# The last experts of a two-layer block: rows normed and turned two experts ahead of their products

### What is the reference?

```python
def _L1_ffn_ref(x, wg, W, b):
    C = T // Ee                                   # 512 rows an expert
    ...
    exp_in = jnp.einsum('tec,th->ech', dispatch, xt)
    exp_out = jnp.einsum('ech,efh->ecf', exp_in, W) + b[:, None, :]
    out = jnp.einsum('tec,ecf->tf', combine, exp_out)
    return out.reshape(Bb, Ss, Hh)
...
x = x + jnp.tanh(g_ffn[1]) * _L1_ffn_ref(_layernorm(x, axis=-1), L1_ffn_wg, L1_ffn_W, L1_ffn_b)
```

### What was edited?

Rows are normed and turned two experts ahead of their products, with four buffers of normed rows in place of three and three of turned rows in place of two. Waits that guard the buffers move by one expert accordingly. For expert 1, TensorE does both halves of a later expert's transposes behind each pair, to get the second expert of lead; ScalarE norms the whole of expert 3 in one go.

```diff
-    rows, xn = [sb(f"g_rows{i}", [P, ST, ROW1]) for i in range(EXPERTS)], [sb(f"g_xn{i}", [P, ST, D]) for i in range(3)]
-    rT = two("g_rT", [P, HALVES, CAP])
+    rows, xn = [sb(f"g_rows{i}", [P, ST, ROW1]) for i in range(EXPERTS)], [sb(f"g_xn{i}", [P, ST, D]) for i in range(4)]
+    rT = [sb(f"g_rT{i}", [P, HALVES, CAP]) for i in range(3)]
...
-            if e >= 3:
-                act.wait_ge(t_ps, ST if e == 3 else turned(e - 3, 1))
+            if e >= 4:
+                act.wait_ge(t_ps, ST if e == 4 else turned(e - 4, 1))
...
         def turned_out(e, j):
             act.wait_ge(t_ps, turned(e, j))
-            if e >= 2:
-                act.wait_ge(y_ps, (e - 2) * ST + 2 * j + 2)
+            if e >= 3:
+                act.wait_ge(y_ps, (e - 3) * ST + 2 * j + 2)
...
         norm(1, 2, ST)
-        for e in range(1, EXPERTS):
+        turned_out(1, 0)
+        norm(2, 0, 2)
+        turned_out(1, 1)
+        norm(2, 2, ST)
+        norm(3, 0, ST)
+        for e in range(2, EXPERTS):
             for j in range(2):
                 turned_out(e, j)
-                if e + 1 < EXPERTS:
-                    norm(e + 1, 2 * j, 2 * j + 2)
+                if e + 2 < EXPERTS:
+                    norm(e + 2, 2 * j, 2 * j + 2)
...
         turn(1, 0)
         product_of_first(3)
         turn(1, 1)
-        for e in range(1, EXPERTS):
-            pair(e, 0)
-            if e + 1 < EXPERTS:
-                turn(e + 1, 0)
-            pair(e, 1)
-            if e + 1 < EXPERTS:
-                turn(e + 1, 1)
+        pair(1, 0)
+        turn(2, 0)
+        turn(2, 1)
+        pair(1, 1)
+        turn(3, 0)
+        turn(3, 1)
+        for e in range(2, EXPERTS):
+            for j in range(2):
+                pair(e, j)
+                if e + 2 < EXPERTS:
+                    turn(e + 2, j)
```

More of the change, by code:

```diff
@@ L2355, in norm @@
                 act.wait_ge(xn_s, ST + first)
-            if e >= 3:
-                act.wait_ge(t_ps, ST if e == 3 else turned(e - 3, 1))
+            if e >= 4:
+                act.wait_ge(t_ps, ST if e == 4 else turned(e - 4, 1))
             for c in range(first, end):
-                nc.scalar.activation(xn[e % 3][:, c, :], rows[e][:, c, 0:D], ACT.Identity, bias=rows[e][:, c, D:D + 1],
+                nc.scalar.activation(xn[e % 4][:, c, :], rows[e][:, c, 0:D], ACT.Identity, bias=rows[e][:, c, D:D + 1],
                                      scale=rows[e][:, c, D + 1:D + 2]).then_inc(xn_s, 1)
@@ L2363, in turned_out @@
             act.wait_ge(t_ps, turned(e, j))
-            if e >= 2:
-                act.wait_ge(y_ps, (e - 2) * ST + 2 * j + 2)
-            nc.scalar.activation(rT[e % 2][:, :, 2 * j * P:2 * (j + 1) * P], ps[e % 2 * 2 + j][:].rearrange("p (h t) -> p h t", h=HALVES),
+            if e >= 3:
+                act.wait_ge(y_ps, (e - 3) * ST + 2 * j + 2)
+            nc.scalar.activation(rT[e % 3][:, :, 2 * j * P:2 * (j + 1) * P], ps[e % 2 * 2 + j][:].rearrange("p (h t) -> p h t", h=HALVES),
                                  ACT.Copy).then_inc(rT_s, 1)
@@ L2441, in product @@
             for h in range(HALVES):
-                ins = nc.tensor.matmul(place(e, c), rT[e % 2][:, h, c * P:(c + 1) * P],
+                ins = nc.tensor.matmul(place(e, c), rT[e % 3][:, h, c * P:(c + 1) * P],
                                        w[e][:, h, :], start=(h == 0), stop=(h == HALVES - 1))
@@ L2456, in turn @@
                 for c in (2 * j, 2 * j + 1):
-                    ins = nc.tensor.transpose(ps[e % 2 * 2 + j][:, (2 * h + c % 2) * P:(2 * h + c % 2 + 1) * P], xn[e % 3][:, c, h * P:(h + 1) * P],
+                    ins = nc.tensor.transpose(ps[e % 2 * 2 + j][:, (2 * h + c % 2) * P:(2 * h + c % 2 + 1) * P], xn[e % 4][:, c, h * P:(h + 1) * P],
                                               S["ident"][:])
```

### What did one profiled run look like?

How to read it: one execution, slowest core, us unless ns; L and a number is a source line. 1 busy time by engine, 2 the same in 40 slices (tenths; PEclk the granted TensorE clock), 3 DMA queues, 4 the chain that set the end, 5 groups by cost and what they waited for, 6 DMA issues and landing times.

```text
span 740.1 us, 15120 instructions
## 1 busy us (share of the span) xinstructions
PE 669.4 (90%) x5465; PEld 477.4 (65%) x5465; DVE 421.7 (57%) x1302; ACT 329.0 (44%) x703; POOL 260.6 (35%) x377
## 2 busy tenths in 40 slices
PE   6999998999999995868999999999899999994991
PEld 4566664666666663656666665657778888882781
DVE  5653747688888856792122222111668888774572
ACT  2334342788888872544122222220545555520560
POOL 4100101344444422015554445233201333354375
PEclk9999999899999997999999999999999999997896
DMA  8649981577777228943362894323513473121942
GB/s 269 216 152 235 245 225 58 82 146 148 147 154 145 67 87 217 99 136 83 59 154 45 221 301 92 68 28 64 194 58 115 143 241 128 63 87 68 289 163 82
DMA packets 105073, 103.14 MB, mean 139 GB/s; under 512 B 22134, under 2 KB 95353, under 8 KB 104996
## 3 DMA queue, kind: packets, MB, share of 16 engines
q1 hardware_dynamic: 95784, 85.72, 44.4%
q0 software_dynamic: 9216, 16.46, 10.1%
HBM read 60.15 MB, written 42.25 MB: 138 GB/s over the span
## 4 chain that ended last, share of the span: by engine, by line
PE 48%; DVE 5%; issue 3%; DMA 2%; POOL 2%; ACT 1%; POOLq 0%; SPq 0%; DVEq 0%; ACTq 0%
PE pc L1574 10%; PE pc L1551 8%; PE pc L2442 4%; PE pc L960 3%; PE pc L2137 3%; PE pc L2130 3%; PE pc L2175 2%; PE pc L2128 2%; PE pc L1527 2%; PE pc L1570 1%; PE pc L2097 1%; PE pc L2197 1%; PE pc L1539 1%; PE pc L1554 1%; DVE d_stats L1863 1%
## 5 line engine op out<-in xcount | busy, mean ns | idle before, releaser
L624 ACT ACTIVATE probs<-pb,b_key_cols 128x512 f32<-128x512 f32 x128 | 91.8, 765 | 6.9 <-PE pb L794 6.7
L490 DVE TENSOR_REDUCE neg_max<-pb 128x4 f32<-128x512 f32 x128 | 81.2, 676 | 4.4 <-PE pb L774 3.7
L1397 POOL DMA_INDIRECT scratch_resid<-y,k_idx x32 | 54.7, 1709 | 82.0 <-DVE y L1459 81.4
L1574 PE MATMUL pc<-w_dn,mid 128*128 128x256 f32 x320 | 73.3, 384 | 0.0
L1502 ACT ACTIVATE mid<-pc,b_up 128x512 f32<-128x512 f32 x35 | 24.1, 687 | 109.7 <-PE pc L1551 109.7
L1574 PEld LDWEIGHTS pc<-w_dn,mid 128*128 128x128 f32 x320 | 59.5, 190 | 12.7 <-issue 5.3
L1551 PE MATMUL pc<-gT,w_up 128*128 128x512 f32 x140 | 61.2, 592 | 0.0
L1459 DVE TENSOR_SCALAR y<-pc,gate 128x256 f32<-128x256 f32 x32 | 15.5, 484 | 65.5 <-PE pc L1574 47.3
L1388 POOL DMA_INDIRECT rows<-scratch_rows,k_idx x32 | 31.2, 976 | 56.7 <-DVE k_idx L1255 44.3
L1551 PEld LDWEIGHTS pc<-gT,w_up 128*128 128x128 f32 x140 | 26.6, 190 | 30.5 <-issue 30.1
L807 PE MATMUL pb<-probs,v_wide 128*32 128x128 f32 x1024 | 42.8, 284 | 0.3
(11 more groups left out here) (360 smaller groups left out, 1465.9 us busy)
## 6 DMA issues: line engine op xcount, KB each, us to landing
qs<-scratch_qparts SPq DMA_DIRECT2D x48, 128.0 KB, 4.3
ks<-scratch_kparts SPq DMA_DIRECT2D x48, 128.0 KB
w_dn<-in_W_down SPq DMA_DIRECT2D x8, 640.0 KB
scratch_slots<-s_zero SPq DMA_DIRECT2D x1, 4160.0 KB, 21.1
c_in<-in_ctx SPq DMA_DIRECT2D x8, 512.0 KB, 6.3
s_x<-in_x SPq DMA_DIRECT2D x8, 512.0 KB, 6.9
scratch_ctxT<-cT SPq DMA_DIRECT2D x8, 512.0 KB, 6.3
scratch_resid<-s_x SPq DMA_DIRECT2D x16, 256.0 KB, 4.1
```

The source lines that it names most:

```text
L490: V.tensor_reduce(neg_max[:, h:h + 4], ps_s[b][:].rearrange("p (h k) -> p h k", h=4), AX.X, ALU.max, negate=True).then_inc(max_s, 1)
L624: A.activation(probs[2 * u + b][:], ps_st[b][:].rearrange("p (h q) -> p h q", h=4), ACT.Exp, bias=key_cols[:, 1, t:t + 1], scale=key_cols[ ...
L1397: pool.indirect_dma_start(out=T["resid"], out_offset=bass.IndirectOffsetOnAxis(ap=S["idx"][:, e, c:c + 1], axis=0), in_=y[e % 2][:, c, :], ...
L1574: ins = nc.tensor.matmul(here(c), mid[e % 2][m][:, c * P:(c + 1) * P], w_dn[e % 2][:, m, :], start=False, stop=(m == MT - 2))
```

### What were the times without the change?

| | before |
|---|---|
| median of 3 runs | 741.13 us (738.89 to 741.79) |
| profiled execution | 741.77 us, span 740.1 us |
| PE busy | 669.4 us (90%) |
| DVE busy | 421.7 us (57%) |
| ACT busy | 329.0 us (44%) |
| POOL busy | 260.6 us (35%) |
| scatters of the result (L2344) | 32, 982 ns each |

### What was expected?

GpSimd's scatter issue was taken to bound the last stage: 699.37 + 28 x 1.28 = 735.2 us for its end, with nothing added by the reordering. Predicted 741.1 us, range 739.2 to 742.8 us.

### What happened to the run time?

The kernel needs nearly the same time, 0.21% more.

| | before | changed |
|---|---|---|
| median of 36 runs | 740.21 us | 741.61 us |
| ratio | | 1.0021 (95% interval 1.0013 to 1.0029) |
| profiled execution | 741.77 us, span 740.1 us | 741.44 us, span 739.6 us |
| first load's issue to last scatter's issue, final stage | 734.16 - 686.23 = 47.93 us | 733.75 - 684.29 = 49.46 us |
| first scatter's issue to last | 40.69 us | 42.03 us |

The changed kernel is 0.21% slower, which is 1.6 us of 740.21 (1.0 to 2.1 us). The spans of the two profiled executions don't show the loss, since the one of the changed kernel came to its final stage 1.94 us sooner. Over the six profiled executions of this document the first load was issued anywhere from 680.38 to 686.23 us, so that start moves by more than the effect.

The account below looks back on a forecast made before the run.

Parts of the forecast that it names:

- strongest slower case: Last stage: ScalarE waits for rows of experts 4 and 5, holding expert 2's second half; 743.6 us; slower by over 0.5%: 0.04.
- the lead of finished results over GpSimd: Last stage: PE's stall costs time only past its lead over GpSimd; passing it by 2.5 us gives 743.6 us.
- GpSimd sets the end: Last stage: 32 scatters, one each 1.28 us, 5.1 us an expert against PE's 4.33; issues end at 735.2 us whatever PE does.
- the slack of a scatter: Scatter at 701.92 us: result ready at about 700.65 us; coming 0.44 us later still leaves 0.8 us.
- the shift of 0.44 us: Products of expert 1's second pair start one group of transposes, 0.44 us, later; claimed to hold up no scatter.
- the order's own shift: Expert 2's products start two groups of transposes, 0.87 us, later; its first scatter's result moves from some 702.8 to 703.7 us.
- how long the wait would be: ScalarE wants rows of experts 4 and 5 at about 700.5 us; loads taking up to 9.4 us land by 702.1 at worst.
- The rivals: Named with the experiments, without chances: TensorE's new order (products one and two transpose groups later), and the moved buffers in SBUF.

### Why was the prediction wrong?

The prediction was no change, 741.1 us. The measured 741.61 us lies inside its range of 739.2 to 742.8 us, but the kernel did become slower, by 0.21% (1.0013 to 1.0029), about 1.5 us. The prediction named the way in which this came about, ScalarE waiting for the loads of experts 4 and 5, as its strongest slower case (743.6 us). Its sum put that wait at nothing: a stall of TensorE was to cost time only where it passed the lead of finished results over GpSimd, and the prediction never worked out that lead for the scatter concerned. That is the step that failed; three errors in it are told below.

**The main cause.** Rows normed two experts ahead make ScalarE want expert 4's rows 2.5 us earlier: the wait began 13.7 us after the stage's first load (698.00 - 684.29), and the kernel before began those norms 16.3 us after it (702.49 - 686.23) and found the rows there. Their wait counts the loads of expert 5 too, which were complete 16.65 us after the first load. ScalarE stood for 2.94 us, and behind it, in its order, stood the copy of expert 2's second half; TensorE stood for 1.44 us at the transposes of expert 4, which come ahead of that half's products. GpSimd, which issues the result's scatters every 1.28 us and sets the end, was left without work for 1.37 us more than its rhythm at its eleventh scatter. With that norm waiting for expert 4's rows alone, and all else of the change in place, the kernel took 740.44 against 739.96 us (ratio 0.9998, 0.9983 to 1.0013), the wait was gone, and the stage from its first load to its last scatter took 47.80 us, against 49.46 with the change and 47.93 before. From the first scatter to the last it took 40.99 us, against 42.03 and 40.69. The stage times come from one profiled execution each.

**What was right: GpSimd sets the end.** The prediction read that TensorE doesn't bound the stage though its products and transposes follow each other without a gap, and that nothing TensorE gains can shorten it. After the change TensorE's last product ends at 724.9 us, and GpSimd issues until 733.75. It also follows that a loss goes through in full once GpSimd is starved, as it has no pause later in which to catch up: the idle time before each scatter behind the eleventh is 0.30 or 0.31 us in both kernels.

**The first error: the slack of a scatter,** the time by which its result may come later without holding it up. The prediction counted it from the end of VectorE's result to the start of its scatter, 1.3 us for the scatter at 701.92 us. But 0.87 us pass between the two even when GpSimd is idle (698.50 to 699.37 us in the kernel before, 705.87 to 706.74 us in the changed one). The slack there was 701.92 - 700.65 - 0.87 = 0.40 us, and the shift of 0.44 us already showed as 0.05 us of idle time. For the eleventh scatter, at 707.04 us with its result done at 704.52 + 0.48 us, the slack was 1.17 us, where the prediction let the stall pass a lead "by 2.5 us" without working out the lead.

**The second: the order's own shift had used up most of that slack.** In the new order two more groups of transposes come ahead of expert 2's second pair of products, which puts it 0.87 us later, and the wait put it from 700.92 us, where it would have begun without one, to 702.58, 1.66 us more. Together 2.5 us (2.62 us by the results' times from the first scatter) against 1.17, which leaves some 1.4 us for GpSimd to stand, as it did. The order alone would have fitted at this scatter, and does: with the wait gone and the order kept, the eleventh scatter came after 0.30 us. It costs about 0.05 us at each of the seventh and the ninth. The prediction took the two one at a time and never added them for the same scatter.

**The third: how long the wait would be.** It put ScalarE's want at 700.5 us and the landing at 702.1 us at worst, so at most 1.6 us. The wait was 2.94 us. The want came 0.6 us earlier (698.00 in a stage that began 1.94 us earlier, so 699.94 in the times of the kernel before), and the wait ended at 700.94, or 702.88 in those times. The bound was built from the longest landing in the view, 9.4 us; the load of expert 5's rows, issued at 690.87 us, took 10.0.

No one of the three explains the loss alone. An estimate from the numbers above: of the 1.4 us by which GpSimd stood, some 0.6 us would be left with the slack counted as the prediction counted it (2.6 - 2.0), some 0.6 us with the load there at 702.1 us, and some 0.5 us without the order's own shift (1.7 - 1.2).

**The rivals.** The larger buffers alone, in the old order, gave 739.49 against 739.96 us (0.9977 to 1.0006). With the new order of TensorE's work kept and the wait taken away, the loss in the stage was gone but for 0.3 us at most, as said above. With the load of expert 5's rows put last, the changed kernel lost 8.6 us and the kernel before 4.8 us against 739.96, with the load landing at the same distance from the stage's start (23.0 us): the two profiled stages lie 5.59 us apart, near the four scatters (5.1 us) by which the changed order wants the rows earlier. The medians, of four runs each, lie 3.9 us apart.

That ScalarE's copy can't pass the norm ahead of it is what the Trainium skill says under "PSUM — Partial Sum Buffer", section "Engine vs sequencer instructions": the queues of ScalarE, VectorE and GpSimd are strictly first in, first out. The trace agrees: the copy of expert 2's second half began at 701.94 us, behind the norm that had waited 2.94 us, while the transposes that it copies had ended at 696.3 us.

**What stays open.** How much the new order costs by itself: without the shared wait the seventh and the ninth scatter still had 0.26 and 0.06 us of idle time more than the rhythm, and one trace can't say whether that comes again. How long ScalarE waits in the executions that were not profiled: the longest landing of a load of rows was 9.4 us in the trace of the kernel before and 10.0 us in that of the changed kernel. The timed ratio of the whole change rests on 36 runs of each kernel, those of the experiments on 12 or 4.

### What carries over to other kernels?

A longer lead on an engine with an ordered queue makes it want later inputs earlier, and what is urgent stands behind that want: let the norm wait for no more than its own rows, or put what is needed now ahead of what may wait. The second was not run here, and it would have to be done on every engine of the chain: with the copy alone put ahead on ScalarE, TensorE would still have stood at the transposes of expert 4, which began at 702.08 us and come ahead of the pair in its order. Before a lead is lengthened, write down for each load when it is there and when it will be wanted, and for the engine that sets the end the slack of each of its first items, with the delay from one engine to the next taken off; add all shifts that fall on the same item. Such a wait is dearest at the start of a stage, where each engine's lead over the next is still short and its loads are still under way. There 2.94 us of waiting cost 1.4 us; 2.99 us of it two experts later cost nothing, as ScalarE was by then so far ahead that TensorE never stood.

### What did the runs show of the hardware?

A scatter on GpSimd starts 0.87 us after the operation on VectorE that it waits for ends (698.50 to 699.37 us in the kernel before, 705.87 to 706.74 us in the changed one; 0.94 us at the first scatter of the stage, 692.53 to 693.47), while in its rhythm GpSimd leaves only 0.30 us between two scatters.

TensorE's clock fell in a long wait or right behind one. The windows of the changed kernel with the late load, us, busy of each engine, granted clock, DMA share and GB/s:

```profile
698.00:700.00 2.00, 0.00 (x0) 0.00 (x0) 0.82 (x2) 0.00 (x0) 1.64 (x2) 0.93 1.08 386
700.00:702.00 2.00, 0.00 (x0) 0.00 (x0) 0.00 (x0) 0.00 (x0) 1.22 (x2) 0.50 0.89 318
...
708.00:710.00 2.00, 2.00 (x8) 1.70 (x7) 0.78 (x2) 2.00 (x5) 0.00 (x0) 0.51 0.00 0
710.00:712.00 2.00, 2.00 (x12) 1.75 (x12) 1.02 (x4) 1.81 (x4) 0.74 (x1) 1.00 0.00 0
```

Before the wait of 7.44 us the granted clock was 1.00, at its end 0.50 (1.2 in place of 2.4 GHz), and it stayed there until about 710 us, 5.5 us after TensorE had begun again. That made the wait dearer by 2.1 us.

The kernel before with the same late load shows it otherwise. TensorE stood for 4.64 us, up to 708.71:

```profile
706.00:708.00 2.00, 0.00 (x0) 0.00 (x0) 0.00 (x0) 0.43 (x1) 1.39 (x3) 1.00 0.33 118
708.00:710.00 2.00, 1.29 (x7) 1.08 (x8) 0.00 (x0) 2.00 (x5) 1.70 (x2) 0.87 0.38 131
710.00:712.00 2.00, 2.00 (x6) 1.64 (x5) 0.00 (x0) 1.58 (x4) 0.07 (x1) 0.50 0.19 66
712.00:714.00 2.00, 2.00 (x10) 1.62 (x10) 1.12 (x3) 0.66 (x2) 0.00 (x0) 0.78 0.00 0
```

The clock was still at 1.00 while TensorE waited and fell only once it was at work again, so that the transposes right behind the wait ran at full speed (0.66 us) and the pair after them did not (3.54 us). The price of a wait in clock is therefore read from the rows behind the wait, not from those in it.

After the 1.44 us wait of the changed kernel itself the clock stayed at 1.00 from 698 to 706 us, so it has no part in the measured 0.21%.
